# Turning the split rest tokens of cross attention by a transposing DMA

### Which function is being tuned?

```python
q = heads(x @ W_q)
probs_t = softmax(q @ heads(text_ehs @ W_k).T * scale)     # 150 text tokens
text_out = probs_t @ heads(text_ehs @ W_v)
qsem = l2norm(probs_t @ text_ehs)                          # per head, 1024 wide
sem = qsem @ l2norm(ip_ehs).T
probs_ip = softmax(q @ heads(ip_ehs @ W_k_ip).T * scale + 0.5 * sem) * mask
out = (text_out + probs_ip @ heads(ip_ehs @ W_v_ip)) @ W_out + b_out + x
```

### What does the change do?

The two transposes of a group on TensorE and the copy on ScalarE go away. The SP queue issues one transposing DMA per group from `e_rest` to `rT`, interleaved with its other transfers: the 16 stacking transfers are cut into pieces that stand between the five turns, and the output is stored in two halves. GpSimd waits for the landing of the turn of a group before it splits the next one. The matmuls with `t_rest` stand behind all matmuls with `t_main` of their group.

```diff
+            def rest_split(i):
+                sp.wait_ge(rest_lo, i + 1)
+            def turn_rest(par):
+                sp.dma_start_transpose(rT[:, par], e_rest.rearrange("p r a h t -> p (r a h t)")
+                                       ).then_inc(ld_rT, 16)
...
                 if loads_ahead(n):
                     sp.wait_ge(xhat_ready, n + 1)
+                rest_split(n * NG)
+                if loads_ahead(n):
                     load_x(n + 2, u)
+                turn_rest(pars(0))
+                if stacks:
+                    queries_split(n + 1)
+                    stack_queries(1 - u, slice(0, 5))
+                rest_split(n * NG + 1)
+                if stacks:
+                    stack_queries(1 - u, slice(5, 6))
+                turn_rest(pars(1))
+                if stacks:
+                    stack_queries(1 - u, slice(6, 11))
+                rest_split(n * NG + 2)
+                if stacks:
+                    stack_queries(1 - u, slice(11, 12))
+                turn_rest(pars(2))
+                if stacks:
+                    stack_queries(1 - u, slice(12, 16))
+                rest_split(n * NG + 3)
                 if not before(n, 1):
-                    if not before(n, 3):
-                        residual_added(sp, n - 2)
                     sp.dma_start(x_res[:, 1 - u, :], x_t[n - 1]).then_inc(ld_res[1 - u], 16)
-                    if not (known(n) and n + 1 >= NT):
-                        stack_queries(n + 1, 1 - u)
+                turn_rest(pars(3))
                 if not before(n, 2):
                     residual_added(sp, n - 1)
-                    sp.dma_start(out_t[n - 2], y[:, u, :]).then_inc(st_y[u], 16)
+                if not before(n, 2):
+                    sp.dma_start(out_t[n - 2][:, 0:HALF], y[:, u, 0:HALF]).then_inc(st_y[u], 16)
+                rest_split(n * NG + 4)
+                if not before(n, 2):
+                    sp.dma_start(out_t[n - 2][:, HALF:C], y[:, u, HALF:C]).then_inc(st_y[u], 16)
+                turn_rest(pars(4))
...
                 if not (known(i) and i < 1):
-                    pool.wait_ge(rT_psum, i)
+                    pool.wait_ge(ld_rT, 16 * i)
...
+                if not (known(i) and i < 2):
+                    pool.wait_ge(prod, i - 1)
                 nc.gpsimd.tensor_tensor(e_rest[:, :, LO], rest_up, e_rest[:, :, HI], ALU.subtract
                                         ).then_inc(rest_lo, 1)
...
-            def copy_rest(i, par):
-                act.wait_ge(rT_psum, i + 1)
-                copy(rT[:, par].rearrange("p a s -> p (a s)"),
-                     ps[:, BANK_T + 1, 0:P].bitcast(F16)).then_inc(rT_ready, 1)
...
                 pe.wait_ge(eT_hi, i + 1)
-                pe.wait_ge(rT_ready, i + 1)
...
+                pe.wait_ge(ld_rT, 16 * i + 16)
+                for pr in range(2):
                     dst = ps[:, BANK_N + pr, 0:2 * W].rearrange("p (h w) -> p h w", h=2)[:, :, 0:WR]
...
-            def transpose_rest(i):
-                pe.wait_ge(rest_lo, i + 1)
-                for pr in range(2):
-                    last = nc.tensor.transpose(
-                        ps[:, BANK_T + 1, pr * P // 2:(pr + 1) * P // 2].bitcast(F16),
-                        e_rest[:, pr].rearrange("p a h t -> p (a h t)"), ident16[:])
-                last.then_inc(rT_psum, 1)
```

More of the change, by code:

```diff
@@ L233, in xattn_program @@
                              "rest_lo"))
-        eT_psum, rT_psum, eT_hi, eT_lo, rT_ready, prod, stats_ready, dots = (
-            sem(n) for n in ("eT_psum", "rT_psum", "eT_hi", "eT_lo", "rT_ready", "prod", "stats_ready", "dots"))
+        eT_psum, eT_hi, eT_lo, ld_rT, prod, stats_ready, dots = (
+            sem(n) for n in ("eT_psum", "eT_hi", "eT_lo", "ld_rT", "prod", "stats_ready", "dots"))
         z_link, z_ready, text_ready, nsq_ready, ninv_ready, chain = (
@@ L367, in _, with queries_split @@
             sp.dma_start(w_stage[:, 1], w_v_ip.rearrange("(c p) n -> p c n", p=P)).then_inc(ld_vip, 16)
-            def stack_queries(n, u):
+            def queries_split(n):
                 if not before(n, 2):
@@ L374, in stack_queries @@
                     sp.wait_ge(q_lo[bank], n + 1)
[L375 to L379, removed]
+            STACKED = [(hl, j, k) for hl in range(2) for j in range(HG) for k in (2 * hl, 2 * hl + 1)]
+            def stack_queries(u, some):
+                for hl, j, k in STACKED[some]:
+                    sp.dma_start(q_stack[32 * k:32 * k + 32, u, j, :],
+                                 q_hl[32 * j:32 * j + 32, hl, :]).then_inc(ld_qs[u], 16)
@@ L381, in _ @@
+            def rest_split(i):
[3 more added lines that the diff above has]
+                                       ).then_inc(ld_rT, 16)
             inputs_read(sp)
-            stack_queries(0, 0)
-            stack_queries(1, 1)
+            for n in range(2):
+                queries_split(n)
+                stack_queries(n, slice(0, 16))
             prepared(sp)
@@ L385, in _, with pars @@
             for n, u, _b, _f in tiles(sp):
+                def pars(g):
+                    return (u * NG + g) % 2
+                stacks = not before(n, 1) and not (known(n) and n + 1 >= NT)
                 if loads_ahead(n):
                     sp.wait_ge(xhat_ready, n + 1)
+                rest_split(n * NG)
+                if loads_ahead(n):
                     load_x(n + 2, u)
+                turn_rest(pars(0))
+                if stacks:
+                    queries_split(n + 1)
+                    stack_queries(1 - u, slice(0, 5))
@@ L401, in _ @@
                 residual_added(sp, n + 1)
-                sp.dma_start(out_t[n], y[:, n % 2, :]).then_inc(st_y[n % 2], 16)
+                for h in range(2):
+                    cols = slice(h * HALF, (h + 1) * HALF)
+                    sp.dma_start(out_t[n][:, cols], y[:, n % 2, cols]).then_inc(st_y[n % 2], 16)
             for k in range(2):
-                sp.wait_ge(st_y[k], 16 * NT // 2)
+                sp.wait_ge(st_y[k], 16 * NT)
         @block.gpsimd
@@ L739, in _ @@
                              (n + 1, 1 - u) if beside else None)
-                    copy_rest(i, par)
                     if not (known(i) and i < 1):
@@ L1010, in add_residual @@
                 if not before(n, 2):
-                    dve.wait_ge(st_y[u], (n - u) * 8)
+                    dve.wait_ge(st_y[u], (n - u) * 16)
                 nc.vector.scalar_tensor_tensor(
@@ L1312, in _ @@
                         main_product(i - 1, 1 - par, (g - 1) % NG, pb)
-                    transpose_rest(i)
                     if g == 0 and not before(n, 2):
```

### What did one profiled run look like?

One profiled execution on the slowest core, in us unless ns is written; L12 is line 12 of the kernel. 1 busy time (PEld: TensorE's weight loads), 2 busy tenths in 40 slices (PEclk: granted clock), 3 DMA queues, 4 the chain that ended last, 5 costly groups with the idle time before them and its releaser, 6 DMA issues.

```text
span 890.8 us, 25667 instructions
## 1 busy us (share of the span) xinstructions
PE 773.2 (87%) x8509; PEld 656.0 (74%) x8509; DVE 756.5 (85%) x2583; ACT 585.0 (66%) x1593; POOL 474.6 (53%) x734
## 2 busy tenths in 40 slices
PE   5996747899999999999999999999999999999785
PEld 3664547787877788878888887778787877788663
DVE  5538957999999999999999999999999999999872
ACT  1122858677777777777777777777777777777640
POOL 1211035565656666656666666656565656666552
PEclk9997969999999999999999999999999999999987
DMA  8473121222222222222222222222222222222100
GB/s 326 163 187 119 31 75 31 61 76 73 71 69 71 70 70 70 70 70 74 74 76 75 76 75 75 61 59 60 72 74 72 71 69 71 70 70 56 54 31 30
DMA packets 49892, 70.10 MB, mean 79 GB/s; under 512 B 15320, under 2 KB 31720, under 8 KB 49840
## 3 DMA queue, kind: packets, MB, share of 16 engines
q1 hardware_dynamic: 49840, 69.45, 26.2%
HBM read 36.41 MB, written 10.49 MB: 53 GB/s over the span
## 4 chain that ended last, share of the span: by engine, by line
PE 57%; DVE 17%; ACT 6%; issue 5%; SPq 1%; DMA 0%; POOL 0%; DVEq 0%; ACTq 0%; POOLq 0%
PE ps L1185 14%; PE ps L1221 11%; PE ps L1240 11%; DVE area L760 6%; PE ps L1197 6%; DVE area L925 6%; ACT area L709 5%; PE ps L1256 4%; DVE area L1002 3%; PE ps L1209 2%; PE ps L1247 2%; PE ps L1223 2%; PE ps L1173 2%; PE ps L1263 1%; SPq L378 1%
## 5 line engine op out<-in xcount | busy, mean ns | idle before, releaser
L603 ACT ACTIVATE area<-ps 128x512 f16<-128x512 f32 (+7 forms) x624 | 273.6, 462 | 149.3 <-PE ps L1256 45.0
L709 ACT ACTIVATE area<-ps,area,row_c 128x150 f32<-128x150 f32 x640 | 256.3, 484 | 49.5 <-DVE area L760 47.6
L1240 PE MATMUL ps<-t_main,area 128*128 128x187 f16 x1920 | 202.5, 246 | 3.5 <-ACT area L603 2.8
L1221 PE MATMUL ps<-wo_hl,area 128*128 128x320 f16 x960 | 163.8, 305 | 44.8 <-DVE area L1002 44.8
L501 POOL TENSOR_TENSOR area<-area,p_up 128x128 f32<-128x128 f32 x160 | 63.9, 400 | 248.4 <-ACT area L709 237.4
L1240 PEld LDWEIGHTS ps<-t_main,area 128*128 128x128 f16 x1920 | 156.5, 98 | 17.4 <-issue 11.4
L941 DVE CUSTOM_DVE_ANT_0 area<-ps,area 128x150 f32<-128x150 f32 x640 | 160.7, 305 | 9.3 <-PE ps L1247 9.2
L925 DVE TENSOR_REDUCE area<-ps 128x4 f32<-128x600 f32 x160 | 125.1, 782 | 45.9 <-PE ps L1197 38.8
L764 DVE SCALAR_TENSOR_TENSOR area<-ps,area 128x512 f16<-128x512 f32 (+2 forms) x256 | 158.4, 649 | 2.1 <-ACT area L603 1.5
L1221 PEld LDWEIGHTS ps<-wo_hl,area 128*128 128x128 f16 x960 | 91.6, 99 | 82.6 <-DVE area L1002 50.3
L1185 PE MATMUL ps<-area,wq_hl 128*128 128x128 f16 x2400 | 146.1, 220 | 3.2 <-DVE area L764 3.2
(11 more groups left out here) (110 smaller groups left out, 962.6 us busy)
## 6 DMA issues: line engine op xcount, KB each, us to landing
area<-area SPq DMA_DIRECT2D x512, 40.0 KB, 1.9
x_in<-in_x SPq DMA_DIRECT2D x32, 320.0 KB, 3.0
area<-in_x SPq DMA_DIRECT2D x32, 320.0 KB, 3.3
out<-area SPq DMA_DIRECT2D x32, 320.0 KB, 2.3
area<-in_L_xattn_W_k SPq DMA_DIRECT2D x2, 1280.0 KB, 10.3
area<-in_L_xattn_W_v SPq DMA_DIRECT2D x1, 2560.0 KB, 17.8
area<-in_L_xattn_W_k_ip SPq DMA_DIRECT2D x1, 2560.0 KB, 10.6
area<-in_L_xattn_W_v_ip SPq DMA_DIRECT2D x1, 2560.0 KB, 9.9
```

The lines of the kernel that those rows point to most:

```text
L603: return nc.scalar.activation(o, i, ACT.Copy, scale=scale)
L709: last = nc.scalar.activation(e[:, g, j, :], src, ACT.Exp, bias=s_bias[:, par, j:j + 1], scale=row_c[:, u:u + 1])
L1221: nc.tensor.matmul(dst, oT[:, o_part, c, :], wo_hl[:, w_part, c, cols], start=((o_part, w_part) == PASSES[0] and c == 0), stop=False)
L1240: nc.tensor.matmul(ps[:, BANK_N + pr, hh * W:(hh + 1) * W], eT[:, par, e_part, j * P:(j + 1) * P], t_main[:, t_part, b, g * HG + j, :], st ...
```

### What were the times without the change?

| what | value |
| --- | --- |
| median of 3 runs (lowest, highest) | 891.56 us (889.6, 891.98) |
| span of the profiled execution | 890.8 us |
| PE busy | 773.2 us (87%) |
| DVE busy | 756.5 us (85%) |
| ACT busy | 585.0 us (66%) |
| POOL busy | 474.6 us (53%) |
| share of the 16 DMA engines of the SP queue's transfers | 26.2% |

### What happened to the run time?

The edit cost 7.4% of the run time.

The kernel with the change takes 957.88 us (median of 4 runs, 956.9 to 960.25) against 891.77 us of the kernel before in the same comparison: a ratio of 1.0744, 95% interval 1.0714 to 1.0774. It is 66 us slower, about 2.07 us for each of the 32 tiles. The profiled execution has a span of 955.7 us.

The account below looks back on a forecast made before the run. No engine alone bounded the kernel before, but a chain of waits through TensorE, VectorE and ScalarE. Afterwards five rounds, 19.7 us, plus queue delays of 2.3 and 2.1 make 24.0 us a tile: 891.56 + 32 x 0.96, about 920 us, range 872 to 985.

Parts of the forecast that it names:

- the circle through one buffer: GpSimd splits, the transposing transfer reads the one buffer, its landing allows the next split: five rounds, 19.7 us before queue delays.
- the length of the circle: Five rounds of split and transfer plus delays in the SP queue: 24.0 us a tile, 1 us over the period.
- the time for a turn to land: Transposing transfer of 64 KB, issue to landing: 2.6 us, estimated between 1.9 us for 40 KB and 3.3 us for 320 KB.
- 4.4 us in the queue: SP queue: second turn starts 2.3 us after its split; stacking ahead of the third and other issues add about 2.1 us.
- The length of a tile before: Tile loop of the kernel before: 23.04 us from one start of the query stacking to the next, 4.61 us a group.
- The gain of 7 to 11 us: TensorE's removed transposes: 0.11 us on the chain in two or three of five groups, 0.22 to 0.33 us a tile.
- ScalarE's freed copy: Copy behind the exponentials on ScalarE, ahead of a copy that mostly waits for VectorE: its removal was given nothing.
- The rival: Turns land after 1.9 us, the circle takes 20.6 us and hides in the period: 881 us; chance of faster 0.38.

### Why the direction was right and the size too small

The forecast was 920 us, 28 us slower, with a range of 872 to 985; measured were 957.88 us, 66 us slower. The time lies in the range, but the loss was more than twice the forecast one.

**The main cause, the circle through one buffer, was named and is shown.** Since GpSimd may split the next group only when the transposing DMA has read the buffer, split, queue, transfer and next split follow each other five times per tile. In the kernel after, 151 of the 160 splits waited for a landing, 303.7 us in all, and one tile from 503.30 to 528.66 us is made up of nothing else: 6.63 us of splits, 4.85 us of waiting for the queue, 13.88 us from issue to the next split. With a second buffer, and the same transfers in the same queue, the kernel took 897.87 us: 60.0 of the 66 us are this circle.

**The step that failed is the length of the circle, 24.0 us a tile where this tile took 25.36: above all, the time for a turn to land was sized too small.** The forecast took 2.6 us for a turn to land, five times, and 4.4 us in the queue. Three of the five turns of that tile, behind short stacking transfers or half a store, released the next split after 2.43 to 2.50 us, so 2.6 us was close for them. The two behind a 320 KB load of x took 3.23 us each, which had not been counted; the five together took 13.88 us for 13.0. The queue cost 4.85 us. Averaged over all tiles it is 14.1 us for 13.0 and 4.5 us for 4.4, so that the queue was sized about right and the transfers were not. With most of each load issued behind its turn, one of those two turns released the split after 2.37 us and the kernel took 932.85 us.

**The length of a tile before was read at an untypical place, which by luck hid part of the error.** The forecast counted its 24.0 us against a tile of 23.04 us, read from around 446 to 470 us of the trace. Further on, in the loop, the group of scores that starts at 619.79 us comes again at 643.56 and 666.79 us, 23.77 and 23.23 us, 23.50 us on average; over the 29 tiles from 161.08 to 838.68 us the mean is 23.37 us. The chain of waits of the kernel before, start and length in us:

```profile
619.79 0.43 PE ps L1197 x4
...
643.56 0.43 PE ps L1197 x4
...
666.79 0.43 PE ps L1197 x4
```

With that mean as the baseline the forecast of 24.0 us would have been only 0.6 us a tile over it, 20 us in all, even further from the measured 66 us.

**The gain of 7 to 11 us from TensorE's freed 0.11 us per group did not come.** The forecast counted it for the case that the circle stays hidden. With all turns but the first two left out, so that the other groups' rest products use the tokens of those two, no circle is left to pay for, and still the kernel took 894.8 us, 3.2 us more than before. In the loop a tile took 23.43 us against 23.37; the first tile's exponentials of the image tokens came 2.2 us later, behind a stretch from 100 to 160 us in which TensorE's mean granted clock was 0.80 against 0.86 of full speed. So the missing gain is shown; what makes up the 3.2 us is shown only in part. The chain counted 0.11 us for the two transposes of a group, but their time did not go away: in their place the weight loads idle for 0.20 us before the next transposes and 0.21 us before the query product, and from the rest matmuls to the end of the next transposes it is 0.81 us with the two transposes in between and 0.81 us without them. So here a share of the chain was what an operation covers there, and not what its removal gave back. Putting the rest matmuls back in their pairs left the time at 895.32 us, so their order is not the reason; with them moved to the end in the kernel before, and nothing else changed, it took 892.06 us, no difference. That ScalarE's freed copy brings nothing was forecast, and no run speaks against it. Why TensorE's next work can't start sooner in the place marked "issue" stays open; the profile shows no releaser.

**The rival, that the circle hides in the period and the kernel comes out at 881 us,** needed turns that land after 1.9 us. The shortest took 2.3, the median 2.4 us, and even with the second buffer, so without the circle, the 897.87 us don't come under the 891.6 us of before.

Put together, as differences of whole times: the change without its turns costs 3.2 us, the turns without the circle 3.1 us more (897.87 against 894.8), and the circle 60.0 us. The queue's new order alone, without turns and with TensorE and ScalarE turning the tokens as before, is worth nothing (891.08 us).

### What carries over to other kernels?

When a transfer takes the place of an on-chip step, add up the closed path through the buffer that it reads (produce, queue, fly, release) and compare it with the time of as many steps; if it is longer, it sets the time, and a second buffer can take it off, here 60 of 66 us. The Trainium skill, page "DMA: Bandwidth & Descriptors", section "Rules for kernel authors", advises to issue a transfer early and to wait for it late, so that its setup overlaps; the runs agree, since with a second buffer, which lets GpSimd wait for a turn one group later, the kernel took 897.87 us instead of 957.88. And before work is taken off an engine to win time, leave it out as a trial: here the kernel without the turns took 894.8 us against 891.6, so nothing was won.

### What did the runs show of the hardware that was not expected?

A transposing transfer holds the issuing queue longer than a plain one. The turn's own rows in the kernel after (duration of the issue in ns, least, median, most; then who waited for it, us and times; then issue to landing):

```profile
L390 SPq DMA_TRANSPOSE area<-area x160: 1167/1189/2387, 123.7 to 928.5; - x160
...
  POOL area L543: 303.7, 151
...
DMA to landing us min/median/max: 2.3/2.4/4.6
```

A stacking transfer takes the queue 0.62 us (3.70 us for 6) and a load 0.34 to 0.56 us. From the start of its issue a turn of 64 KB lands after 2.4 us and a stacking transfer of 40 KB after 1.9 us; that difference is about the one between their issues, 1.19 against 0.62 us. The Trainium skill, page "Advanced Engine Details and Errata", section "X-Bar Transpose (TRN2)", says that transpose DMAs are as fast as regular ones. Counted from the issue this trace differs at this size, with 2.4 us to landing for 64 KB turned against 1.9 us for 160 KB stored plainly, and the measurement decides here; behind the issue the turn takes no longer than a stacking transfer (1.2 against 1.3 us).

The turn is cut small: packets under 512 B rise from 15,320 to 61,912 with the change, 291 for each of the 160 turns. A turn behind a 320 KB load released the next split after 3.23 us instead of about 2.45, though load and turn share no data. Over the whole trace the two turns of a tile that follow a load land after 3.0 and 3.1 us in the median, the other three after 2.3 to 2.4 us; with most of each load issued behind its turn, all five land after 2.3 to 2.4 us.

VectorE's small operation between maxima and exponentials (4 numbers per row) became faster with the change, 399 ns on average instead of 621. Before, the shortest took 229 ns, and one of them took 1.50 us from 448.19 us and ended at 449.69, just as GpSimd's addition of the bias ended (448.13 + 1.54 us). So it may be that GpSimd's long operations now fall elsewhere. In line with that, the mean is 623 ns with the turns left out, and 523 ns with the turns and two buffers; there the tiles from 589 to 682 us take 23.33 us, against 23.50 us before (605 to 699 us). That the two engines hold each other up is read from these rows and was not tried.
